# Attention scores from fp32r high and low parts in two 64-row halves of the array, instead of six bf16 products in 96 rows

## The chip, the cores and the metric

The kernel runs on one core of one Trainium2 chip. The metric is the device time of one execution in microseconds. The core's engines are TensorE (PE, whose weight loads the profile lists as PEld), VectorE (DVE), ScalarE (ACT), GpSimd (POOL) and SyncE (SP), which issues most of the DMAs.

## The reference

The input x has 2 sequences of 2048 tokens of width 256. It is normalised (layer norm), and from the result two things are computed: causal attention with 16 heads of width 16, and a mixture of 8 experts with two chosen per token, a capacity of 1024 and a small dense network for tokens that overflow.

```python
xn = _layernorm(x)
q, k, v = (split(xn @ W.T + b) for W, b in ((Wq, bq), (Wk, bk), (Wv, bv)))   # (b, h, t, 16)
q, k = apply_rope(q), apply_rope(k)
att = jnp.einsum('bhqd,bhkd->bhqk', q, k) / math.sqrt(16)
att = jax.nn.softmax(jnp.where(mask, att, -jnp.inf), axis=-1)
s = jnp.einsum('bhqk,bhkd->bhqd', att, v).reshape(b, t, d) @ Wo.T + bo
g = _silu(ffn(xn))
out = x + s * g
```

Everything is float32.

## The kernel before

The kernel has five parts in a fixed order, each a block in which every engine has its own instruction list, and the engines meet by semaphores. `normalise_route_project` normalises x, computes the routing, and then, in the projection, walks over 8 pairs of a 512-token chunk and a sequence half: it makes q and k (four pieces of 128 rows), rotates them, splits them, and writes them to DRAM, beside the values and the small dense network. `run_experts` computes the experts. `attend` is attention, with the mix of the experts' results on POOL beside it. `finish` projects the output.

**Splitting.** Products that need more than one pass are made from parts. Projections and experts use two fp32r parts, high and low, in three products (`three_products`, L82). For q and k the projection makes three bf16 parts: the first on ScalarE (`first`, L541), the rest on VectorE (L673), the second on ScalarE (`second`, L546), the third on POOL (L513). Each is stored by SP to its own DRAM tensor qk0, qk1 or qk2 (L473). POOL issues in between the 64 indirect sends of token rows to the experts' buffers (L507).

**Operands of attention.** `load_heads` lays the parts of q and k one above the other, 16 rows for each of the six pairs of parts in `PAIRS`, so that one product over 96 rows gives the score. For a group of four heads that is 24 loads of q and 6 of k. Rows 96 and 97 hold the negative row maximum (in two parts, `top_part`) beside rows of ones in k, so that a score product over 98 rows has the maximum already subtracted. The buffers of the first sequence lie in the memory that held the normalised x (`store` in the profile's names), those of the second are `qs` and `ks`.

**Order of attention.** There are 8 groups (4 sets of heads, 2 sequences), and every group has 40 steps. A step has a block of 512 queries and one of 128 keys. In a step TensorE issues, in this order: the maxima product of head 0 (L1436, 128 queries by up to 512 keys into `p_m`), the two score products of heads 0 and 1 (L1458, into `p_s`), maxima of head 1, scores of heads 2 and 3, maxima of head 2, the value product of the step two back (L1473, `p_y`, four heads in four strips of 32 columns), maxima of head 3. The maxima run 20 steps ahead (`LAG`) of the scores, into the next group where there is one. VectorE reduces each `p_m` (L1367), of which there are three banks, and ScalarE exponentiates each pair of heads of `p_s` (L1332). Where a block touches the diagonal, a product of the 128-row identity with a mask is added: L1439 for the maxima, L1461 for the scores. `STEPS` has the query block j and the key block k, with a score mask where k >= 4j; `MAXES` has the maxima, with a mask where c == j.

When the maxima of a block of 512 queries are complete, TensorE transposes them (L1446), VectorE splits them (L1382, L1383) and SP stores the two parts into rows 96 and 97 of q (`tops_in`, L1209). TensorE waits for this at the first step of each block. SP's list for a group is: load the heads and the values of the group after (`load`), store the maxima of block 2, store two blocks of y, store the maxima of block 3, of block 0 of the next group, y, of block 1 of the next group, y.

## Time and profile before

| what | value |
|---|---|
| time, median of 3 runs | 1600.92 us (1591.1 to 1600.93) |
| profiled execution | span 1603.7 us; nothing beside the span is shown for it |
| projection | 89 to 256 us |
| experts | 277 to 564 us |
| attention | 573 to 1533 us |
| output projection | the rest |

The table's stages are read from the first and last instructions of each part in the timeline. A row of a timeline merges neighbouring instructions of one form, and its time runs from the first start to the last end; the matmuls overlap, so the distance between starts is the rate, not their length.

### The profile page before, as it was taken

What the parts mean: (1) busy time and instruction counts of PE and PEld (TensorE: products, weight loads), DVE (VectorE), ACT (ScalarE), POOL (GpSimd) and SP (SyncE); (2) the same over time, 40 slices, a digit from 0 to 9 for tenths busy, and PEclk for the clock granted to TensorE, in tenths of its full rate; (3) what the DMA queues carried; (4) which work ended last, traced back from release to release, by engine and by line L of the source; (5) the groups of instructions that cost most, each with busy time, mean ns of one, the idle gap of its engine ahead of it and who ended that gap; (6) DMA issues with size and microseconds to landing.
All of it is one profiled execution on the core that took longest, in us unless ns stands there. A gap on an engine that the chain in (4) does not pass through costs nothing. (4 is left out here: it accounts for less than half of the span.)

```text
span 1603.7 us, 27331 instructions
## 1 busy us (share of the span) xinstructions
PE 1412.7 (88%) x8850; PEld 766.9 (48%) x8850; DVE 1085.9 (68%) x1961; ACT 809.0 (50%) x1070; POOL 527.5 (33%) x483
## 2 busy tenths in 40 slices
PE   2778884999999949999899999899998998999965
PEld 1457663888888912334333334333333333333244
DVE  7498784444444379878687788688787777878234
ACT  1235553444444301666565566565565665666831
POOL 3746666122111069899899200000000000000013
PEclk9679897999999966999899999999999999999987
DMA  8868886244326257316417206107008008000125
GB/s 284 297 245 270 274 275 231 93 124 135 108 92 91 41 185 109 97 48 105 100 52 112 62 9 87 40 8 103 26 8 120 8 8 124 20 8 25 34 94 203
DMA packets 139405, 174.52 MB, mean 109 GB/s; under 512 B 16593, under 2 KB 105042, under 8 KB 139026
## 3 DMA queue, kind: packets, MB, share of 16 engines
q1 hardware_dynamic: 131602, 151.97, 37.1%
q0 software_dynamic: 7680, 20.98, 4.7%
q8 instruction: 68, 1.11, 0.3%
q14 instruction: 55, 0.45, 0.1%
HBM read 96.88 MB, written 71.57 MB: 105 GB/s over the span
## 5 line engine op out<-in xcount | busy, mean ns | idle before, releaser
L1367 DVE TENSOR_REDUCE tops<-p_m 128x1 f32<-128x512 f32 (+3 forms) x1280 | 704.5, 602 | 175.3 <-PE p_m L1439 84.4
L1332 ACT ACTIVATE probs<-p_s 128x1024 f32<-128x1024 f32 (+3 forms) x640 | 545.3, 896 | 390.0 <-PE p_s L1458 200.6
L1473 PE MATMUL p_y<-probs,vs 128*32 128x512 f32 (+3 forms) x2560 | 300.7, 545 | 0.0
L1436 PE MATMUL p_m<-store 96*128 96x512 bf16 (+3 forms) x640 | 221.8, 379 | 47.0 <-DVE tops L1367 16.9
L1630 POOL TENSOR_TENSOR mix<-mix,x_kept 128x1024 f32<-128x1024 f32 x8 | 18.8, 2346 | 688.0 <-DVE mix L1623 688.0
L1436 PE MATMUL p_m<-ks,qs 96*128 96x512 bf16 (+3 forms) x640 | 209.8, 357 | 18.2 <-DMA qs<-top_part 15.2
L1458 PE MATMUL p_s<-store 98*128 98x512 bf16 (+3 forms) x640 | 182.8, 356 | 0.0
L1458 PE MATMUL p_s<-qs,ks 98*128 98x512 bf16 (+3 forms) x640 | 180.8, 355 | 1.5 <-ACT probs L1332 0.9
L1436 PEld LDWEIGHTS p_m<-store 96*128 96x128 bf16 x640 | 58.1, 99 | 214.8 <-DVE tops L1367 152.7
L1436 PEld LDWEIGHTS p_m<-ks,qs 96*128 96x128 bf16 x640 | 56.6, 98 | 179.4 <-DVE tops L1367 127.7
L952 DVE TENSOR_TENSOR hid_e<-p_eu,gelu_e 128x512 f32<-128x512 f32 x64 | 44.2, 691 | 118.4 <-ACT gelu_e L910 118.4
L1439 PE MATMUL p_m<-hide_q,ident_b 128*128 128x128 bf16 x512 | 115.5, 228 | 0.0
L1461 PE MATMUL p_s<-hide_k,ident_b 128*128 128x128 bf16 x512 | 103.0, 221 | 0.0
L1473 PEld LDWEIGHTS p_y<-probs,vs 128*32 128x32 f32 x2560 | 51.6, 108 | 96.5 <-issue 74.8
L1458 PEld LDWEIGHTS p_s<-qs,ks 98*128 98x128 bf16 x640 | 59.4, 99 | 59.1 <-ACT probs L1332 21.9
L910 ACT ACTIVATE gelu_e<-p_eg 128x512 f32<-128x512 f32 x64 | 38.3, 598 | 96.7 <-PE p_eu L82 96.7
L1458 PEld LDWEIGHTS p_s<-store 98*128 98x128 bf16 x640 | 61.0, 100 | 40.7 <-issue 5.1
L507 POOL DMA_INDIRECT xb<-store,send x64 | 70.8, 1106 | 25.9 <-issue 14.8
L82 PE MATMUL p_d<-w_h,hid_eh 128*128 128x256 f32 x256 | 72.8, 284 | 0.0
L82 PE MATMUL p_d<-w_h,hid_el 128*128 128x256 f32 x256 | 71.7, 280 | 0.0
L82 PE MATMUL p_d<-w_l,hid_eh 128*128 128x256 f32 x256 | 71.7, 280 | 0.0
L1284 POOL DMA_INDIRECT got<-ob,fetch x64 | 64.6, 1009 | 20.4 <-issue 9.7
(215 smaller groups left out, 2263.7 us busy)
## 6 DMA issues: line engine op xcount, KB each, us to landing
qk<-q_part SPq DMA_DIRECT2D x96, 128.0 KB, 2.2
xb<-zeros SPq DMA_DIRECT2D x8, 1024.0 KB, 6.1
v<-v_out SPq DMA_DIRECT2D x8, 1024.0 KB, 4.9
rows<-xb SPq DMA_DIRECT2D x8, 1024.0 KB, 7.4
ob<-e_out SPq DMA_DIRECT2D x8, 1024.0 KB, 5.5
vs<-v SPq DMA_DIRECT2D x8, 1024.0 KB, 17.7
yt<-y SPq DMA_DIRECT2D x32, 256.0 KB, 2.1
store<-qk SPq DMA_DIRECT2D x96, 64.0 KB
```

Source lines behind the costliest of these rows:

```text
L82: mm = pe.matmul(out, weights[a], moving[b], start=first and n == 0, stop=last and n == 2)
L507: nc.gpsimd.indirect_dma_start(a["xb"], bass.IndirectOffsetOnAxis(ap=send[:, k, t:t + 1], axis=0), xr_all[:, t, :], None).then_inc(sent, 16)
L910: s_.activation(gelu[n % 2][:], p_g[n % 2][:], ACT.Gelu).then_inc(gelu_ready, 1)
L952: v.tensor_tensor(hid[n % 2][:], p_u[n % 2][:], gelu[n % 2][:], ALU.mult).then_inc(hid_ready, 1)
L1284: nc.gpsimd.indirect_dma_start(got[k][t % 2][:], None, a["ob"], bass.IndirectOffsetOnAxis(ap=keep["fetch"][:, k, t:t + 1], axis=0)).then_i ...
L1332: s_.activation(probs[s % 3][:, 2 * r:2 * r + 2, 0:w], p_s[r][:, :, 0:w], ACT.Exp).then_inc(p_ready, 1)
L1367: v.tensor_reduce(tops[j % 2][:, h, t % TC, c:c + 1], p_m[unit[0] % MB][:, 0:w], AX.X, ALU.max).then_inc(max_read, 1)
L1436: mm = t_.matmul(out[:, 0:w], qs[bb][0:KS, j, h, (t % TC) * P:(t % TC + 1) * P], ks[bb][0:KS, h, c * CH:c * CH + w], start=True, stop=not ...
L1439: mm = t_.matmul(out[:, w - P:w], ident_b[:], hide_q[:], start=False, stop=True)
L1458: mm = t_.matmul(p_s[r][:, hh, 0:CH - skip], ks[b][:, h, k * P:(k + 1) * P], qs[b][:, j, h, skip:CH], start=True, stop=not diagonal)
L1461: mm = t_.matmul(p_s[r][:, hh, 0:P], ident_b[:], hide_k[:], start=False, stop=True)
L1473: mm = t_.matmul(p_y[h * R:(h + 1) * R, skip:CH], vs[b][:, k, h * R:(h + 1) * R], probs[s % 3][:, h, 0:CH - skip], start=(k == 0), stop=(s ...
```

## The change

q and k are split into two fp32r parts, high and low, instead of three bf16 parts. A score is now three products high by high, high by low and low by high, 48 rows, with the two rows of the maximum 50. Two heads lie one above the other: the even head of a pair in rows 0 to 49 of the array, the odd one in rows 64 to 113, each a product by itself over its own rows. The operands of a group take 12 loads. The maxima's parts are stored by 8 DMAs a block instead of 2. The order of a step stays as it was, except that the score masks of a pair stand behind both of its products. In the projection the second rounding on ScalarE and the subtraction on POOL are gone; VectorE writes the low part, and POOL waits for the high part between its sends. The first sequence's operands have a tensor of their own, allocated where `store` was once the projection is over; VectorE fills its rows of ones at the start of the experts.

```diff
--- before.py
+++ after.py
@@ -27,8 +27,11 @@
 F4 = F // 4
 KF = F // P
 SLOTS = E * CAP
-PAIRS = ((0, 0), (0, 1), (0, 2), (1, 0), (1, 1), (2, 0))
-KS = len(PAIRS) * HD
+HP = HG // 2
+HALF = P // 2
+Q_PARTS = ("h", "h", "l")
+K_PARTS = ("h", "l", "h")
+KS = len(Q_PARTS) * HD
 KM = KS + 2
 R = 2 * HD
 WW = 2 * KD * F + KF * D
...
@@ -392,8 +395,8 @@
         with_sin = [sb(f"with_sin{s}", [P, CH]) for s in range(2)]
         q = [sb(f"q{s}", [P, CH]) for s in range(2)]
-        q_rest = [sb(f"q_rest{s}", [P, CH]) for s in range(2)]
-        q_part = [[sb(f"q_part{m}{s}", [P, CH], BF16) for s in range(2)] for m in range(3)]
+        q_high = [sb(f"q_high{s}", [P, CH], F32R) for s in range(2)]
+        q_low = [sb(f"q_low{s}", [P, CH], F32R) for s in range(2)]
         fr_h = sb("fr_h", [P, KD, CH], F32R)
         fr_l = sb("fr_l", [P, KD, CH], F32R)
         gelu = sb("gelu", [P, CH])
...
@@ -464,14 +468,13 @@
                 for u in range(2):
                     tok = bass.ds(i * CH + u * T, CH)
-                    pairs = bass.ds(i * (CH // 2) + u * (T // 2), CH // 2)
                     for n in range(2 * KD):
                         w, k = divmod(n, KD)
                         piece = i * 8 + (4 * u + n + 1 + CREDIT)
-                        for m in range(3):
-                            sp.wait_ge(q_part_ready[m], piece)
-                            sp.dma_start(a[f"qk{m}"][w, k].rearrange("p (n two) -> p n two", two=2)[:, pairs],
-                                         q_part[m][n % 2][:].rearrange("p (n two) -> p n two", two=2)).then_inc(q_stored[m][n % 2], 16)
+                        sp.wait_ge(high_ready, piece)
+                        sp.dma_start(a["qkh"][w, k][:, tok], q_high[n % 2][:].bitcast(F32)).then_inc(high_stored[n % 2], 16)
+                        sp.wait_ge(low_ready, piece)
+                        sp.dma_start(a["qkl"][w, k][:, tok], q_low[n % 2][:].bitcast(F32)).then_inc(low_stored[n % 2], 16)
                     sp.wait_ge(v_kept, i * 4 + (2 * u + 2))
                     sp.dma_start(a["v"][tok, :].rearrange("(t p) c -> p t c", p=P),
                                  v_out[u][:].rearrange("p t h c -> p t (h c)")).then_inc(v_stored[u], 16)
...
@@ -507,16 +509,12 @@
                     nc.gpsimd.indirect_dma_start(
                         a["xb"], bass.IndirectOffsetOnAxis(ap=send[:, k, t:t + 1], axis=0), xr_all[:, t, :],
                         None).then_inc(sent, 16)
-                pool.wait_ge(q_part_ready[1], m + 1 + CREDIT)
-
-                pool.wait_ge(q_stored[2][m % 2], 16 * (m // 2) + CREDIT)
-                nc.gpsimd.tensor_tensor(q_part[2][m % 2][:], q_rest[m % 2][:], q_part[1][m % 2][:],
-                                        ALU.subtract).then_inc(q_part_ready[2], 1)
+                pool.wait_ge(high_ready, m + 1 + CREDIT)
             pool.wait_ge(sent, 16 * 2 * NT)
         @block.scalar
         def _(act):
-            open_up(act, qf_ready, q_part_ready[0], q_part_ready[1], down_kept)
+            open_up(act, qf_ready, high_ready, down_kept)
             s_ = nc.scalar
             act.wait_ge(ones_set, 2)
...
@@ -537,13 +535,8 @@
                     def first(n):
                         act.wait_ge(q_ready, i * 8 + (4 * u + n + 1))
-                        act.wait_ge(q_stored[0][n % 2], i * (16 * 4) + (16 * (2 * u + n // 2) + CREDIT))
-                        s_.copy(q_part[0][n % 2][:], q[n % 2][:]).then_inc(q_part_ready[0], 1)
-
-                    def second(n, u=u):
-                        act.wait_ge(q_rest_ready, i * 8 + (4 * u + n + 1 + CREDIT))
-                        act.wait_ge(q_stored[1][n % 2], i * (16 * 4) + (16 * (2 * u + n // 2) + CREDIT))
-                        s_.copy(q_part[1][n % 2][:], q_rest[n % 2][:]).then_inc(q_part_ready[1], 1)
+                        act.wait_ge(high_stored[n % 2], i * (16 * 4) + (16 * (2 * u + n // 2) + CREDIT))
+                        s_.copy(q_high[n % 2][:], q[n % 2][:]).then_inc(high_ready, 1)
                     def values(n):
                         act.wait_ge(v_made, i * 4 + (2 * u + n + 1))
...
@@ -663,15 +648,15 @@
                         st.mark(v.tensor_tensor(with_sin[n % 2][:], turned[n % 2][:], sin[:, pos], ALU.mult))
                         st.wait()
-                        dve.wait_ge(q_rest_ready, i * 8 + (4 * u + max(n - 1, 0) + CREDIT))
+                        dve.wait_ge(low_ready, i * 8 + (4 * u + max(n - 1, 0) + CREDIT))
                         v.tensor_tensor(q[n % 2][:], with_cos[n % 2][:], with_sin[n % 2][:], ALU.add).then_inc(q_ready, 1)
                     def rest(n):
-                        dve.wait_ge(q_part_ready[0], i * 8 + (4 * u + n + 1 + CREDIT))
-
-                        dve.wait_ge(q_part_ready[2], i * 8 + (4 * u + max(n - 1, 0) + CREDIT))
-                        v.tensor_tensor(q_rest[n % 2][:], q[n % 2][:], q_part[0][n % 2][:],
-                                        ALU.subtract).then_inc(q_rest_ready, 1)
+                        dve.wait_ge(high_ready, i * 8 + (4 * u + n + 1 + CREDIT))
+
+                        dve.wait_ge(low_stored[n % 2], i * (16 * 4) + (16 * (2 * u + n // 2) + CREDIT))
+                        v.tensor_tensor(q_low[n % 2][:], q[n % 2][:], q_high[n % 2][:].bitcast(F32),
+                                        ALU.subtract).then_inc(low_ready, 1)
                     dve.wait_ge(gu_made, i * 2 + (u + CREDIT))
                     for k in range(KD):
...
@@ -855,6 +841,7 @@
             def pair(i, left):
                 if left == 2:
+                    sp.wait_ge(ones_rows, 2)
                     load_heads(sp, a, keep["heads"], keep["heads_loaded"], 0, 0, 0)
                 for u in range(2):
                     if u + 2 < left:
...
@@ -939,6 +926,8 @@
                                                  in1=xt_h[c][:, k].bitcast(F32), op0=ALU.mult, op1=ALU.subtract)
                 ins.then_inc(xt_low, 1)
+            for e in range(2):
+                v.memset(keep["heads"][1][e * HALF + R:(e + 1) * HALF].bitcast(F32), 1.0).then_inc(ones_rows, 1)
             for c in range(RC):
                 rows_low(0, 0, c)
...
@@ -1017,17 +1006,14 @@
 def load_heads(sp, a, into, sem, i, hg, b):
-    for w, dst in enumerate(into):
-        for n, pair in enumerate(PAIRS):
-            src = a[f"qk{pair[w]}"][w].rearrange("k p n -> (k p) n")
+    for w, (dst, parts) in enumerate(zip(into, (Q_PARTS, K_PARTS))):
+        for n, part in enumerate(parts):
+            src = a[f"qk{part}"][w].rearrange("k p n -> (k p) n")
             src = src[bass.ds(i * (HG * HD) + hg * (HG * HD), HG * HD), b * T:(b + 1) * T]
-            src = src.rearrange("(h d) n -> d h n", d=HD)
-            if w == 1:
-                sp.dma_start(dst[n * HD:(n + 1) * HD], src).then_inc(sem, 16)
-            else:
-
-                for c in range(CPB):
-                    sp.dma_start(dst[n * HD:(n + 1) * HD, c], src[:, :, c * CH:(c + 1) * CH]).then_inc(sem, 16)
+            src = src.rearrange("(p e d) n -> e d p n", e=2, d=HD)
+            for e in range(2):
+                first = e * HALF + n * HD
+                sp.dma_start(dst[first:first + HD].bitcast(F32), src[e]).then_inc(sem, 16)
 def late_in(sp, a, sums, b, sem):
...
@@ -1088,13 +1074,13 @@
         UNITS = HG * S + CPB
         q0, k0 = keep["heads"]
-        qs = [q0, sb("qs1", [KM, CPB, HG, CH], BF16)]
-        ks = [k0, sb("ks1", [KM, HG, T], BF16)]
+        qs = [q0, sb("qs1", [P, HP, T], F32R)]
+        ks = [k0, sb("ks1", [P, HP, T], F32R)]
         vs = [sb(f"vs{b}", [P, T // P, HG * R]) for b in range(B)]
         probs = [sb(f"probs{r}", [P, HG, CH]) for r in range(3)]
         tops = [sb(f"tops{r}", [P, HG, TC, CPB]) for r in range(2)]
         neg_top = [sb(f"neg_top{r}", [P, P]) for r in range(2)]
-        top_part = [[sb(f"top_part{m}{r}", [HG * TC, P], BF16) for r in range(2)] for m in range(2)]
+        top_part = [[sb(f"top_part{m}{r}", [HG * TC, P], F32R) for r in range(2)] for m in range(2)]
         ident_f = sb("ident_f", [P, P])
         ident_b = sb("ident_b", [P, P], BF16)
         hide_q = sb("hide_q", [P, P], BF16)
...
@@ -1206,8 +1196,11 @@
                 sp.wait_ge(max_read, value)
                 for m in range(2):
-                    sp.dma_start(qs[b][KS + m:KS + m + 1, j].rearrange("o h (t n) -> o (h t) n", t=TC),
-                                 top_part[m][j % 2][:]).then_inc(top_stored[j], 16)
+                    for h in range(HG):
+                        p, top = half(h)
+                        row, first = top + KS + m, (h % 2 * HP + p) * TC
+                        sp.dma_start(qs[b][row:row + 1, p, j * CH:(j + 1) * CH].bitcast(F32).rearrange("o (t n) -> o t n", t=TC),
+                                     top_part[m][j % 2][first:first + TC].bitcast(F32)).then_inc(top_stored[j], 16)
             def y_out(i, b, j):
                 sp.wait_ge(y_ready, count(i, b, CPB, j + 1, CREDIT))
...
@@ -1237,6 +1230,7 @@
             def group(i, b, follows, last):
                 if follows:
+                    sp.wait_ge(rows_set, 4)
                     sp.wait_ge(pv_done, count(i, b, S, 0, CREDIT))
                     load(i, b, 1 - b)
                 if last:
...
@@ -1272,7 +1266,8 @@
         @block.gpsimd
         def _(pool):
-            for n, (rows, what) in enumerate([(t[:], 0.0) for t in neg_top] + [(ks[b][KS:KM], 1.0) for b in range(B)]):
+            for n, (rows, what) in enumerate([(t[:], 0.0) for t in neg_top]
+                                             + [(ks[1][e * HALF + R:(e + 1) * HALF].bitcast(F32), 1.0) for e in range(2)]):
                 nc.gpsimd.memset(rows, what).then_inc(rows_set, 1)
                 pool.wait_ge(rows_set, n + 1)
             st = Steps(pool, mix_steps)
...
@@ -1364,7 +1359,7 @@
                 w = min(CH, (t + 1) * P - c * CH)
                 for h in range(HG):
                     dve.wait_ge(max_made, value(i, b, unit[0] + 1))
-                    v.tensor_reduce(tops[j % 2][:, h, t % TC, c:c + 1], p_m[unit[0] % MB][:, 0:w], AX.X, ALU.max
+                    v.tensor_reduce(tops[j % 2][:, h % 2 * HP + h // 2, t % TC, c:c + 1], p_m[unit[0] % MB][:, 0:w], AX.X, ALU.max
                                     ).then_inc(max_read, 1)
                     unit[0] += 1
                 if n in ENDS:
...
@@ -1433,7 +1429,9 @@
                 diagonal = c == j
                 bank_free(i, b)
                 out = p_m[unit[0] % MB]
-                mm = t_.matmul(out[:, 0:w], qs[bb][0:KS, j, h, (t % TC) * P:(t % TC + 1) * P], ks[bb][0:KS, h, c * CH:c * CH + w],
+                p, top = half(h)
+                rows = slice(top, top + KS)
+                mm = t_.matmul(out[:, 0:w], qs[bb][rows, p, t * P:(t + 1) * P], ks[bb][rows, p, c * CH:c * CH + w],
                                start=True, stop=not diagonal)
                 if diagonal:
                     mm = t_.matmul(out[:, w - P:w], ident_b[:], hide_q[:], start=False, stop=True)
...
@@ -1446,21 +1444,22 @@
                 t_.transpose(p_m[unit[0] % MB][:, 0:P], neg_top[j % 2][:], ident_f[:]).then_inc(max_made, 1)
                 unit[0] += 1
-            def scores(i, b, s, h):
+            def scores(i, b, s, r):
                 j, k = STEPS[s]
-                r, hh = divmod(h, 2)
                 skip = P * max(k - TC * j, 0)
                 diagonal = k >= TC * j
-                if hh == 0:
-
-                    pe.wait_ge(p_ready, count(i, b, 2 * S, 2 * (s - 1) + r + 1 if b or s else 0, CREDIT))
-                mm = t_.matmul(p_s[r][:, hh, 0:CH - skip], ks[b][:, h, k * P:(k + 1) * P],
-                               qs[b][:, j, h, skip:CH], start=True, stop=not diagonal)
+
+                pe.wait_ge(p_ready, count(i, b, 2 * S, 2 * (s - 1) + r + 1 if b or s else 0, CREDIT))
+                for hh in range(2):
+                    p, top = half(2 * r + hh)
+                    rows = slice(top, top + KM)
+                    mm = t_.matmul(p_s[r][:, hh, 0:CH - skip], ks[b][rows, p, k * P:(k + 1) * P],
+                                   qs[b][rows, p, j * CH + skip:(j + 1) * CH], start=True, stop=not diagonal)
                 if diagonal:
-                    mm = t_.matmul(p_s[r][:, hh, 0:P], ident_b[:], hide_k[:], start=False, stop=True)
-                if hh == 1:
-                    mm.then_inc(s_made, 1)
+                    for hh in range(2):
+                        mm = t_.matmul(p_s[r][:, hh, 0:P], ident_b[:], hide_k[:], start=False, stop=True)
+                mm.then_inc(s_made, 1)
             def values(i, b, s):
                 j, k = STEPS[s]
...
@@ -1499,11 +1498,9 @@
                     if leads:
                         maxima(i, b, n, bb, 0)
                     scores(i, b, s, 0)
-                    scores(i, b, s, 1)
                     if leads:
                         maxima(i, b, n, bb, 1)
-                    scores(i, b, s, 2)
-                    scores(i, b, s, 3)
+                    scores(i, b, s, 1)
                     if leads:
                         maxima(i, b, n, bb, 2)
                     if s == 2:
...
@@ -1642,15 +1639,14 @@
             "fits": sb("fits", [P, NT]), "fetch": sb("fetch", [P, 2, NT], I32),
         }
-        keep["store"] = sb("store", [P, NT * D])
-        half = NT * D // 2
-        q, k = (keep["store"][0:KM, n * half:(n + 1) * half].bitcast(BF16) for n in range(2))
-        keep["heads"] = [q.rearrange("p (c h n) -> p c h n", c=CPB, h=HG), k.rearrange("p (h n) -> p h n", h=HG)]
         keep["heads_loaded"] = ctx.enter_context(nc.semaphore("heads_loaded"))
         with ExitStack() as early:
             keep["w_first"] = early.enter_context(nc.sbuf_tensor("w_first", [P, WW], F32))
             keep["w_first_loaded"] = early.enter_context(nc.semaphore("w_first_loaded"))
-            normalise_route_project(nc, a, keep)
+            with ExitStack() as front:
+                keep["store"] = front.enter_context(nc.sbuf_tensor("store", [P, NT * D], F32, side="right"))
+                normalise_route_project(nc, a, keep)
+            keep["heads"] = [ctx.enter_context(nc.sbuf_tensor(name, [P, HP, T], F32R, side="right")) for name in ("qs0", "ks0")]
             run_experts(nc, a, keep)
         keep["wo"], keep["bo"] = sb("wo", [P, KD, D]), sb("bo", [P, D])
```

## Rows read from the trace of the kernel before

**Rows 1.** The page: busy time, share of the span and instructions of each engine.

```profile
PE 1412.7 (88%) x8850; PEld 766.9 (48%) x8850; DVE 1085.9 (68%) x1961; ACT 809.0 (50%) x1070; POOL 527.5 (33%) x483
```

**Rows 2.** Windows: stretch, length, busy us (instructions) by engine, granted clock, DMA share, GB/s.

```profile
100.00:200.00 100.00, 84.93 (x417) 69.33 (x416) 81.66 (x131) 53.34 (x96) 66.24 (x57) 0.90 0.75 251
...
892.40:1009.00 116.60, 110.56 (x773) 42.81 (x773) 90.57 (x172) 69.91 (x84) 1.06 (x2) 0.97 0.30 47
975.00:1009.00 34.00, 29.48 (x220) 12.31 (x217) 26.89 (x50) 18.82 (x25) 0.00 (x0) 1.00 0.95 140
1009.00:1092.40 83.40, 80.26 (x548) 29.87 (x549) 63.15 (x121) 51.18 (x59) 0.00 (x0) 0.96 0.03 12
```

**Rows 3.** Timeline of TensorE, a full step: start, us, engine, line, out<-in, count.

```profile
1143.75 1.06 PE L1473 MATMUL p_y<-probs,vs 128*32 128x512 f32 x8
...
1145.19 0.60 PE L1458 MATMUL p_s<-store 98*128 98x512 bf16 x2
...
1146.28 0.38 PE L1436 MATMUL p_m<-store 96*128 96x512 bf16 x1
1146.59 1.06 PE L1473 MATMUL p_y<-probs,vs 128*32 128x512 f32 x8
```

**Rows 4.** Timeline of VectorE in the same step, idle time and releaser in brackets.

```profile
1145.17 2.48 DVE L1367 TENSOR_REDUCE tops<-p_m 128x1 f32<-128x512 f32 x4 [0.35 <-PE p_m L1436]
```

**Rows 5.** Timeline of TensorE, a step in which both kinds of mask occur.

```profile
1155.21 1.06 PE L1473 MATMUL p_y<-probs,vs 128*32 128x512 f32 x8
...
1156.72 0.22 PE L1461 MATMUL p_s<-hide_k,ident_b 128*128 128x128 bf16 x1
1156.78 0.27 PE L1458 MATMUL p_s<-store 98*128 98x256 bf16 x1
...
1157.83 0.64 PE L1473 MATMUL p_y<-probs,vs 128*32 128x512 f32 x4
```

**Rows 6.** Groups by form, TensorE: count, busy us, mean ns, idle before.

```profile
L1436 PE MATMUL p_m<-store 96*128 96x512 bf16 x448 | 173.6, 413 | 17.0 <-DMA store<-top_part 14.1 <-DVE tops L1367 2.6
...
L1439 PE MATMUL p_m<-hide_q,ident_b 128*128 128x128 bf16 x512 | 115.5, 228 | 0.0
L1461 PE MATMUL p_s<-hide_k,ident_b 128*128 128x128 bf16 x512 | 103.0, 221 | 0.0
...
L82 PE MATMUL p_eg<-xt_h,w_h 128*128 128x512 f32 x128 | 51.0, 398 | 0.0
```

**Rows 7.** Waits of TensorE in attention: us in total, times, longest.

```profile
PE p_m L1436 <- DMA qs<-top_part: 15.2, 3, 6.5
PE p_m L1436 <- DMA store<-top_part: 14.1, 3, 6.9
```

**Rows 8.** Timeline of TensorE at the third row block of a group.

```profile
1008.96 0.61 PE L1436 MATMUL p_m<-ks,qs 96*128 96x512 bf16 x1 [4.12 <-DMA qs<-top_part]
```

**Rows 9.** Timeline of SP's queue (SPq) in that group, and of one later store.

```profile
975.21 12.60 SPq L1030 DMA_DIRECT2D store<-qk  x24
...
991.46 12.80 SPq L1209 DMA_DIRECT2D qs<-top_part  x2
...
1420.64 1.14 SPq L1209 DMA_DIRECT2D qs<-top_part  x2
```

**Rows 10.** Timeline of TensorE around the value bias in the projection.

```profile
229.71 0.28 PE L82 MATMUL p_vd<-wqkv_l,xh_in 128*128 128x256 f32 x1
229.83 0.28 PE L82 MATMUL p_vd<-wqkv_h,xl_in 128*128 128x256 f32 x1
230.03 0.38 PE L750 MATMUL p_vd<-bv_h,ones_rowr 1*128 1x256 f32 x1
...
230.69 0.28 PE L82 MATMUL p_vd<-wqkv_l,xh_in 128*128 128x256 f32 x1
```

**Rows 11.** Waits in the projection: us in total, times, longest.

```profile
PE p_vd L82 <- ACT v_out L551: 18.1, 6, 4.4
```

**Rows 12.** Waits of TensorE over the whole span.

```profile
PE p_t L976 <- DMA nw<-in_normw: 21.1, 1, 21.1
```

37 lines of the change are left out of this document (17 added, 20 removed).

## The prediction, made before the changed kernel was run

> **What bounds the kernel now.** I read the page's busy line first: over the span TensorE is busy 88%, VectorE 68% [rows 1]. Then windows by stage [rows 2]: the projection (100 to 200 us) shares its time among TensorE (84.9), VectorE (81.7) and the DMA queues (0.75); one attention group (892.4 to 1009) takes 116.6 us with TensorE busy 110.6, VectorE 90.6 and ScalarE 69.9. There are eight such groups, 40 steps each, so attention decides.
>
> A full step in the order of TensorE's instructions [rows 3]: p_y starts at 1143.75 and again at 1146.59, so a step takes 2.84 us. The bf16 512-column products follow each other at 0.218 us (1146.28 less 1145.19 holds five starts); eight make 1.74. The p_y block spends 2 x 512 columns at 2.4 GHz, 0.85 (p_y in two passes of four column strips at once). 2.84 - 1.74 - 0.85 leaves 0.25 us, all around p_y: 0.09 between the end of the last p_m stream and p_y, the rest after it. VectorE works 2.48 and waits 0.35 in the same step [rows 4]. TensorE's stream is the bound and VectorE is next, close behind. A step with both diagonals confirms it: 1155.21 to 1157.83 is 2.62 us without a stop, the masks among them at 0.06 (1156.72 to 1156.78) [rows 5]. The mask products (ident_b) are 512 for p_m and 512 for p_s [rows 6]: by eight groups and four heads, 16 of a group's 40 steps carry a p_m mask and 16 a p_s mask. Laid against each other by the two step lists, a lag of 20 steps apart, 8 steps have both, 8 only the p_m mask, 8 only the p_s mask and 16 none.
>
> One more stop stands in each group: TensorE waits for the row maxima at the third row block [rows 7], 29.3 us in six waits, and starts again slowly (the product after it takes 0.61 us where the same form takes 0.38 to 0.41 [rows 6, 8]; the granted clock of a group is 0.97, not 1.00 [rows 2]). SP explains it: 30 head loads, then the 1 MB value load, and behind that the 4 KB store of the maxima blocks its queue for 12.8 us [rows 9]. From the group's start to that point takes 34 us at 95% DMA share [rows 2], whatever TensorE does.
>
> **The products themselves.** An fp32r product of 512 columns lasts 398 ns in the experts, the bf16 one of p_m 413 [rows 6], so at full width I take 0.218 for both. A narrow one may not: fp32r products of 256 columns start 0.118 apart [rows 10], and that is the least I allow, since none here is narrower; 128 bf16 columns take 0.06 [rows 5]. The two step lists hold 256 such products: **+15 us** (0 if the load hides).
>
> **The two halves.** Heads alternate between rows 0-49 and rows 64-113. If the halves work at once, as the four strips of p_y do, the second of a pair starts at most 0.118 [rows 10] after the first, and saves 0.10. In a step without masks the eight products chain through both halves (p_m below, p_m above, p_s above, p_s below, and so on), four times 0.218 and three times 0.118, 1.23 us for 1.74; but VectorE's 2.48 then binds, so at most 0.36 is gained of 2.84, and less where a step is already at VectorE's pace; I take 0.25 for 121 such steps (7 x 16, and 9 in the last group): **-30 us**. In 179 led steps with a mask only the two p_s pairs can overlap, 0.20: **-36 us**. The lower bound on the saving is none, since no row here shows two row halves at once.
>
> **The price of changing the shape of the array.** This is where I expect the change to lose. Before, p_m, p_s and both masks all use the full height, and only p_y changes shape, twice a step for 0.25, 0.125 a change. After it, each mask (128 rows) stands between half-height products. What would 128 rows, few rows, 128 rows cost? The value bias does just that with 1-row weights: from 229.83 to 230.69 four 256-column products take 0.86 us, where four in a row take 0.47 (0.118 each) [rows 10]; the first bias product starts 0.20 after the product ahead of it instead of 0.118. That is 0.195 a change. A change into a bf16 mask has the short load, and one back into half height the fp32r one, so the mean lies between: I take **0.16**, with 0.125 and 0.195 as the nearest bounds, and 0 as the far one.
>
> The Trainium skill, "TensorEngine Tiling (Array Packing)", Key Properties, says that changing the tiling mode, not just the tile, drains the engine; the bias rows agree for another pair of modes, and no run here yet shows the 64-row mode. Were the drain nothing, the sum would lose its largest term, which is the first rival.
>
> The count: a step with a p_m mask has M0, mask, p_s pair, M1, mask, p_s pair, M2, mask, p_y, M3, mask, next M0: nine changes where two were, seven more. A p_s mask adds two per pair, four more. Per led group 16 x 7 + 16 x 4 = 176; seven groups 1232; the last group, led for half of it, 74 + 32 = 106. 1338 x 0.16 = **+214 us**. Steps with masks are TensorE's already [rows 5], so nothing hides it. After p_y the first load is an fp32r one; by the growth of the narrow product above I take 0.05, in 179 steps: **+9 us**.
>
> **The maxima wait.** In the first 12 steps of a group 60 changes add 9.6 us, so TensorE reaches the third row block after the loads are done, and the wait with its slow restart goes: **-35 us** (29.3 [rows 7], and 0.2 us for each of the first few products: about 1 us each). What is late next is nothing; TensorE simply is the bound there too. If TensorE were faster instead, the wait would stay: head loads are 12 issues for 30 but carry the same 3 MB to 16 partitions at a time. The store of the maxima becomes 8 issues for 2, at 0.57 each on SP (two of them are 1.14 [rows 9]): 3.4 us later for each of 32 turns. Behind it queue only the y stores and the next heads' loads, whose readers are over 10 us away; at the fourth row block about 4 slow steps cover it. With the forecast, nothing; if TensorE is fast, 3.5 per group.
>
> **The projection.** ScalarE loses 32 second roundings, and with them TensorE's 18.1 us of waiting for v_out [rows 11] shrink. POOL loses its 32 subtractions and keeps the sends, which wait now for the high part, an earlier one. SP stores two parts for three. Against it, bytes to DRAM grow from 384 to 512 KB a piece, 4 MB in all, in a stage with a DMA share of 0.75 at 251 GB/s [rows 2]: 16 us if the queues bound it alone. Bounds +16 and -18; I take **-8 us**, as TensorE waits for ScalarE there and not for a DMA. Two fills of 32 x 4096 values on VectorE before the experts hide behind the 21.1 us wait for their rows [rows 12]; without that cover some 10 us, by VectorE's 0.62 us for 512 values [rows 4]. The fills of ones on POOL stand before work that ends 600 us ahead of the kernel. The 20 steps of maxima ahead of attention are VectorE's at 0.62 a product [rows 4]; a mask with two changes makes TensorE's unit 0.6: **+3 us**, bounds 0 and 8.
>
> **Sum:** 15 - 30 - 36 + 214 + 9 - 35 - 8 + 3 = +132 on the profiled execution, whose span of 1603.7 is all the time shown for it and stands 2.8 us over the median of three runs, 1600.92. So 1735.7 - 2.8, **1733 us**. With 0.125 a change it is 1686, with 0.195 it is 1780.
>
> **Rivals.**
> *Faster: changes of height cost nothing.* TensorE then falls under VectorE everywhere. A group is its first 34 us, which the DMA holds, and VectorE's 63.2 us in the remaining 83.4 [rows 2] with 3 to 4 us of gaps at the p_y blocks: 101 for 117, so -112 over seven groups, -5 in the last, -8 in the projection: 1476. The later maxima stores give back up to 24: **1476 to 1500**. For it: the four strips of p_y do overlap, and TensorE is the bound. Against: the bias rows.
> The Trainium skill, "TensorE: Matmul & The Clock Gate", Part 3, reports 3.07 times the rate from four row tiles of 32 rows; by that the pairs would nearly double TensorE's rate, and with free changes this rival's time would follow. No row here shows row tiles at work.
> *No difference:* if the loads are drawn ahead of a change after all, it costs about 0.07, 94 us, and the overlaps (66) and the projection, with the maxima wait left as it is, cancel it with the loads: about **1600**.
> *Slower still: the halves do not overlap.* The -66 is gone: **about 1800**. For it: no row shows row halves at once; against: different strips of columns do run at once.
> *The change does not do what it says* (50 rows are run as the full height): no changes, no overlap, 15 + 9 + 3 - 8 gives about **1620**. A mask 0.06 instead of 0.2 us behind a narrow product tells it apart.
>
> **Chances.** Forecast 0.48 (1670 to 1785); no overlap 0.09; run as full height 0.05; cancels 0.08; free changes 0.30. The rows on which the forecast rests are of another mode with one row, which is why the faster case keeps so much. The range must reach into it: **1480 to 1785** leaves out the no-overlap case and part of the faster one. The forecast's own range is 1670 to 1785. About 1% is what a measurement of this kernel can tell from no change: faster 0.31, same 0.07, slower 0.62.
>
> **What would show it.** The step without masks falls from 2.84 to about 2.5 and VectorE stops waiting there; the step at [rows 5] grows from 2.62 to above 4; the mask product starts 0.15 us or more after the half-height one has run out. p_s pairs start 0.1 apart. The wait of TensorE on top_part vanishes. I am wrong if masks follow half-height products at 0.06; then VectorE is busy over 85% in a group, and the top_part wait is as long as now or longer.

## The result, and the profile after

The changed kernel takes **2005.99 us** (median of four runs, 1955.28 to 2054.89); the kernel before, run beside it, 1598.29. Its four executions spread from 1955 us at a mean granted clock of 0.76 to 2055 at 0.70, and ratios with their intervals, here and below, are taken from the faster executions alone (here 1955.28 and 1970.12). The ratio is 1.228, 95% interval 1.220 to 1.235. Forecast were 1733 us and 1480 to 1785. The profiled execution has a span of 1968.3 us, against 1603.7 before. The sign was right, the size was not: the rise between the two spans, 364.6 us, is 2.8 times the forecast 132.

The page of the kernel after, TensorE's busy time and its granted clock in 40 slices:

```profile
PE 1829.5 (93%) x8850; PEld 958.4 (49%) x8850; DVE 1102.4 (56%) x1963; ACT 805.0 (41%) x1038; POOL 476.5 (24%) x451
...
PEclk9599989999955569678567758756555985685788
```

The same 8850 matmuls are busy 1829.5 us where they were busy 1412.7 [rows 1]. VectorE (1102.4) and ScalarE (805.0) are within 2% of what they were, so nothing but TensorE explains the rise. The second line of the fence, the clock, is the new thing. From slice 14 to the end of attention the granted clock wanders between 0.5 and 0.9; before, a group of attention had 0.97 [rows 2]. Windows of the kernel after (columns as in [rows 2]): the experts, the whole of attention, its slowest group, a stretch of one group.

```profile
260.00:542.00 282.00, 282.00 (x1650) 247.88 (x1650) 117.09 (x158) 126.15 (x196) 52.14 (x14) 0.99 0.35 95
623.00:1898.00 1275.00, 1262.92 (x6007) 509.45 (x6003) 704.55 (x1282) 564.39 (x665) 228.62 (x263) 0.67 0.22 38
1253.00:1446.00 193.00, 189.71 (x777) 74.44 (x780) 95.28 (x174) 71.90 (x84) 0.00 (x0) 0.56 0.18 29
1080.00:1095.00 15.00, 15.00 (x101) 6.08 (x99) 9.70 (x19) 8.26 (x10) 0.00 (x0) 1.00 0.01 1
```

The experts run at 0.99. Attention takes 1275 us instead of 899 and runs at a mean of 0.67. The clock has two levels, 1.2 and 2.4 GHz, so 0.67 means about two thirds of the time at the lower: 829 of the 1275 us by the clock's own record, against 48 of 899 before. The changed kernel isn't short of work there: TensorE is busy in 189.7 of the slowest group's 193 us. It works, most of the time at half speed. The full groups do the same work in 151 us (clock 0.76) to 193 us (0.56), the longer the lower their clock.

At 2.4 GHz single steps look as forecast. Timeline of TensorE after, where the clock rises: a step without masks at 1.2 GHz (1011.56 to 1015.72), one in which the clock rises halfway, and one with the maxima's masks at 2.4 GHz (columns as in [rows 3]).

```profile
1011.56 1.94 PE L1472 MATMUL p_y<-probs,vs 128*32 128x512 f32 x8
...
1015.72 1.93 PE L1472 MATMUL p_y<-probs,vs 128*32 128x512 f32 x8
...
1019.59 1.07 PE L1472 MATMUL p_y<-probs,vs 128*32 128x512 f32 x8
...
1021.52 0.40 PE L1434 MATMUL p_m<-ks,qs 48*128 48x512 f32 x1
1021.85 0.23 PE L1437 MATMUL p_m<-hide_q,ident_b 128*128 128x128 bf16 x1
1022.01 0.50 PE L1457 MATMUL p_s<-qs,ks 50*128 50x512 f32 x2
...
1022.83 1.07 PE L1472 MATMUL p_y<-probs,vs 128*32 128x512 f32 x8
```

The p_y block, which the change does not touch, takes 1.94 us at the low clock and 1.07 at the high one: everything in the stretch slows down, not only the new products. The mask starts at 1021.85, 0.33 us behind the start of a half-height product whose 512 columns last 0.218, so 0.11 is the change into full height. The pair behind it starts 0.16 after a mask of 0.06: 0.10 back, and the pair itself lasts 0.50 where one that follows a product lasts 0.40 (e3 below), 0.10 more for its weight loads. So 0.11 in and 0.20 back, and the mean is near the 0.16 of the forecast.

Timeline after: a step with both kinds of mask at 2.4 GHz (1031.09 to 1035.22) and one at 1.2 GHz (858.55 to 865.33), both with the widths of [rows 5].

```profile
858.55 1.94 PE L1472 MATMUL p_y<-probs,vs 128*32 128x512 f32 x8
...
865.33 1.94 PE L1472 MATMUL p_y<-probs,vs 128*32 128x512 f32 x8
...
1031.09 1.06 PE L1472 MATMUL p_y<-probs,vs 128*32 128x512 f32 x8
...
1035.22 1.07 PE L1472 MATMUL p_y<-probs,vs 128*32 128x512 f32 x8
```

4.13 us where [rows 5] had 2.62: "above 4" was the sign named. At the low clock it is 6.78. If for each of the 40 steps of a group (from one p_y block to the next) the shortest of its times in groups 2 to 7 is taken, a group sums to 135 us. The forecast was 135 too (116.6, and 137 us of attention terms over seven and a half groups). That they agree is in part luck. Eight of the 40 steps, the first seven and the one across the group's end, ran wholly or in part at 1.2 GHz in each of these groups, so the 135 holds low clock. The other 32, all at 2.4 GHz, sum to 93.3 us where the kernel before without its maxima wait (e10 below) has 83.0, 10 us more; the forecast's own terms give some 17 for them (an estimate: 131 of a group's 176 changes at 0.16, less the overlaps). **So the costs of the steps were forecast nearly right, if anything too high, and the clock at which the steps run was left out.**

What TensorE waits for after: the row maxima, which cost 29.3 us in [rows 7], are down to the 0.8 us at the end of the row below (by form, columns as in [rows 6]), and two waits ahead of attention (the second fence, columns as in [rows 7]) have shrunk too.

```profile
L1457 PE MATMUL p_s<-qs,ks 50*128 50x512 f32 x896 | 305.4, 592 | 3.1 <-ACT probs L1327 2.2 <-DMA qs<-top_part 0.8
```

```profile
PE p_t L965 <- DMA nw<-in_normw: 16.0, 1, 16.0
...
PE p_vd L85 <- ACT v_out L544: 10.3, 5, 2.7
```

### The profile page after: what moved, and what is told of

Its sections match the earlier page's. It is cut to its first block and busy times, and to the rows that moved or that the text cites. A ratio compares the mean times of both kernels' runs of the same rounds, so it can differ in the third digit from the quotient of the medians.

```text
span 1968.3 us, 27079 instructions
## 1 busy us (share of the span) xinstructions
PE 1829.5 (93%) x8850; PEld 958.4 (49%) x8850; DVE 1102.4 (56%) x1963; ACT 805.0 (41%) x1038; POOL 476.5 (24%) x451
## 5 line engine op out<-in xcount | busy, mean ns | idle before, releaser
L1362 DVE TENSOR_REDUCE tops<-p_m 128x1 f32<-128x512 f32 (+3 forms) x1280 | 734.5, 606 | 543.0 <-PE p_m L1437 308.6
L1434 PE MATMUL p_m<-ks,qs 48*128 48x512 f32 (+3 forms) x1280 | 636.8, 591 | 23.5 <-DMA hide_k<-in_hide_before_row 9.0
L1434 PEld LDWEIGHTS p_m<-ks,qs 48*128 48x128 f32 x1280 | 277.5, 252 | 442.7 <-DVE tops L1362 224.6
L1472 PE MATMUL p_y<-probs,vs 128*32 128x512 f32 (+3 forms) x2560 | 420.6, 744 | 0.0
L1457 PE MATMUL p_s<-qs,ks 50*128 50x512 f32 (+3 forms) x1280 | 416.4, 545 | 3.1 <-ACT probs L1327 2.2
L1457 PEld LDWEIGHTS p_s<-qs,ks 50*128 50x128 f32 x1280 | 201.4, 253 | 50.9 <-ACT probs L1327 19.6
L1437 PEld LDWEIGHTS p_m<-hide_q,ident_b 128*128 128x128 bf16 x512 | 51.4, 100 | 140.9 <-issue 128.4
L1461 PEld LDWEIGHTS p_s<-hide_k,ident_b 128*128 128x128 bf16 x512 | 31.6, 104 | 75.3 <-issue 68.2
L1297 POOL TENSOR_SCALAR part<-got,cw 128x256 f32<-128x256 f32 x64 | 58.5, 924 | 8.4 <-DMA got<-ob,fetch 8.4
L945 DVE TENSOR_TENSOR hid_el<-hid_e,hid_eh 128x512 fp32r<-128x512 f32 x64 | 56.4, 881 | 0.7
```

Of the source, the lines that this page charges most:

```text
L945: v.tensor_tensor(hid_l[c][:, f], hid[(n - 1) % 2][:], hid_h[c][:, f].bitcast(F32), ALU.subtract).then_inc(hid_low, 1)
L1297: st.mark(g.tensor_scalar(part[k][:], got[k][t % 2][:], cw[:, 2 + k, t:t + 1], None, ALU.mult))
L1362: v.tensor_reduce(tops[j % 2][:, h % 2 * HP + h // 2, t % TC, c:c + 1], p_m[unit[0] % MB][:, 0:w], AX.X, ALU.max).then_inc(max_read, 1)
L1434: mm = t_.matmul(out[:, 0:w], qs[bb][rows, p, t * P:(t + 1) * P], ks[bb][rows, p, c * CH:c * CH + w], start=True, stop=not diagonal)
L1437: mm = t_.matmul(out[:, w - P:w], ident_b[:], hide_q[:], start=False, stop=True)
L1457: mm = t_.matmul(p_s[r][:, hh, 0:CH - skip], ks[b][rows, p, k * P:(k + 1) * P], qs[b][rows, p, j * CH + skip:(j + 1) * CH], start=True, st ...
```

## The theories

**The changes.** Each change of height empties the array, 1338 of them put a hole of 0.1 us beside every mask, and such an array is given the low clock. **The type.** fp32r products of few rows are slow by themselves, or draw the low clock. **The height.** A product over 48 or 50 rows leaves most of the array at rest; alone it draws the low clock, and two at once, one in each half, mostly do not. By this theory the changes matter twice, by their own time and because they part the pairs. The eleven experiments tell these apart. The letters in the expectations belong to each experiment; the height was not among the theories when the first four were written down.

## The experiments

**e1: the changed kernel without mask products.**

```
-    mm = t_.matmul(out[:, w - P:w], ident_b[:], hide_q[:], ...)
-    for hh in range(2): mm = t_.matmul(p_s[r][:, hh, 0:P], ident_b[:], hide_k[:], ...)
```

> The changed kernel without its mask products (the output is not causal inside the diagonal blocks). No change between half and full height is left, only those around p_y. Theory A (the changes of height cost 0.16 us each and also bring the granted clock down): the granted clock in attention is back at 0.93 or more, a group takes about 101 us by VectorE and the maxima store, and the time is 1470 to 1530 us. Rival B (half-height fp32r products by themselves keep the clock low, the changes cost only themselves): 214 us of changes go, but the clock in attention stays under 0.8 and the time is over 1650 us.

Measured: 1591.34 us, ratio 0.993 (0.989 to 0.996). Attention as a window:

```profile
602.00:1519.00 917.00, 868.83 (x5047) 373.05 (x5039) 674.16 (x1282) 549.76 (x665) 243.01 (x279) 0.82 0.29 55
```

Taking out 1024 masks and their changes gives back 379 us (spans of 1968.3 and 1589.5), but the clock is still 0.82, at 1.2 GHz in 338 of the 917 us. So the masks aren't the whole cause: neither theory had this.

**e2: the kernel before, with the same number of changes.** Each mask becomes two bf16 products over 64 rows in one half. The score products keep their full height, so the changes stand where the changed kernel has them.

```
-    mm = t_.matmul(out[:, w - P:w], ident_b[:], hide_q[:], start=False, stop=True)
+    mm = masked(out[:, w - P:w], hide_qh, h % 2)
...
+    for s in range(2):
+        mm = t_.matmul(out, ident_h[e * 64:(e + 1) * 64, s], hide[e * 64:(e + 1) * 64, s], ...)
```

> The kernel before, all products bf16 at 96 and 98 rows as they were, but each mask made by two products over 64 rows of one half instead of one over 128, the score masks of a pair behind both products. This puts the 1338 changes of height into the kernel before and nothing else but 1024 more narrow products of 0.06 us (61 us). Theory A: the changes cost 0.14 to 0.16 us each (about 200 us, less 35 for the maxima wait), and the granted clock in attention falls to about 0.7 as in the changed kernel: 1950 to 2150 us. Rival B (it is the half-height fp32r products that bring the clock down): the clock stays above 0.93 and the time is 1780 to 1850 us. If changes of height cost nothing, 1600 to 1660.

Measured: 1750.23 us, ratio 1.089 (1.084 to 1.094).

```profile
654.00:1678.00 1024.00, 1010.26 (x6983) 329.67 (x6975) 701.12 (x1282) 560.82 (x665) 227.54 (x262) 0.98 0.25 47
```

The same 1338 changes, and the clock stays at 0.98. The changes alone are out as its cause; the rival had the clock right, and put the time somewhat too high. The time gives an estimate of the price of a change in bf16: 147 us slower than the kernel before beside it, less 61 for 1024 more products of 0.06, plus about 35 for the maxima wait that went, by 1338: 0.09 us.

**e3: the changed kernel with each mask in its head's own half**, as two bf16 products over 64 rows. The only changes of height left are those at p_y, as in the kernel before.

```
-    mm = t_.matmul(out[:, w - P:w], ident_b[:], hide_q[:], start=False, stop=True)
+    mm = masked(out[:, w - P:w], hide_qh, h % 2)
...
-    mm = t_.matmul(p_s[r][:, hh, 0:P], ident_b[:], hide_k[:], start=False, stop=True)
+    mm = masked(p_s[r][:, hh, 0:P], hide_kh, hh)
```

> The changed kernel with every mask made by two bf16 products over the 64 rows of its head's own half, so that only p_y changes the shape of the array. Theory A: 1338 changes go, 1024 narrow products of 0.06 us come (some beside the other half), the granted clock in attention is 0.93 or more, and the time is 1490 to 1570 us, faster than the kernel before. Rival B: the clock in attention stays under 0.8 and the time is 1680 to 1850 us.

Measured: 1582.5 us, ratio 0.984 (0.980 to 0.989): far below the changed kernel, and 1.6% below the kernel before. Neither theory's range holds it: the time is over the first one's 1570 and the clock, 0.91, under its 0.93. Its attention, and a full step of it:

```profile
610.00:1514.00 904.00, 869.28 (x6979) 426.76 (x6975) 673.29 (x1282) 552.98 (x665) 246.74 (x283) 0.91 0.31 56
```

```profile
1001.12 1.06 PE L1485 MATMUL p_y<-probs,vs 128*32 128x512 f32 x8
1002.11 0.50 PE L1447 MATMUL p_m<-ks,qs 48*128 48x512 f32 x2
1002.45 0.40 PE L1470 MATMUL p_s<-qs,ks 50*128 50x512 f32 x2
...
1003.82 1.06 PE L1485 MATMUL p_y<-probs,vs 128*32 128x512 f32 x8
```

Two p_s products of 512 columns together last 0.40 us, which is what one lasts: both halves stream at once, the second starting within a hundredth of a microsecond of the first. The Trainium skill, "TensorE: Matmul & The Clock Gate", Part 3, tells of such overlap between row tiles, for four of 32 rows; for two of 64 this row agrees. Yet the step is 2.70 us for 2.84 in [rows 3], because VectorE is next: its reductions take 2.48 [rows 4], and it waits 0.22 in this step. At 1.2 GHz the kernel is in 166 of 904 us, not in 829 of 1275.

**e4: only the maxima's masks in the halves**, the scores' masks full height. 64 of the 176 changes a group are left.

```
-    mm = masked(p_s[r][:, hh, 0:P], hide_kh, hh)
+    mm = t_.matmul(p_s[r][:, hh, 0:P], ident_b[:], hide_k[:], start=False, stop=True)
```

> As the run before, but only the masks of the maxima are made in halves; the score masks stay at full height, so that 64 changes a group are left of 176 (about 512 + a few in all, 82 us at 0.16). Theory A: between the two, 1600 to 1750 us, with a granted clock in attention between 0.75 and 0.95. Rival B: the clock as low as in the changed kernel, time 1800 to 1900 us.

Measured: 1668.68 us (1651 to 1685).

```profile
609.00:1589.00 980.00, 960.82 (x6475) 443.22 (x6471) 682.09 (x1282) 558.37 (x665) 245.23 (x282) 0.88 0.27 51
```

Inside the range of its first theory, and between e3 and the changed kernel in all things, changes, low clock (242 of 980 us) and time, but far nearer to e3. By the spans (1583.5, 1659.3 and 1968.3) the changes of the scores' masks, rather over a third of all, cost 76 us, and those of the maxima's masks 309. That is no fixed price per change. Whether it is because the loss steepens with the number of changes, or because a mask of the maxima stands between products that are alone anyway, these two runs can't tell.

**e5: e3 with all four heads in the lower half.** The same products, rows and masks, no changes, but no two of them at once.

```
-    return h // 2, h % 2 * HALF
+    return h // 2, 0
```

Two heads read the same operand here, so the values differ; the number and shape of the products don't.

> As the kernel with all masks in halves (1582 us), but all four heads use the rows 0 to 49, so that no two products run at once (the scores are then of wrong heads: rows 64 to 113 are read by nobody). TensorE's stream is then the bound again, 8 products of 0.22 us and p_y in a step, with never more than half of the array's rows in a score product. Theory C (the granted clock falls when the array has little work in it over time, and a lone half-height product is little work): the clock in attention falls under 0.8, 1850 to 2100 us. Rival D (only the time in which TensorE has a product counts, whatever its height): the clock stays above 0.93 and the time is 1630 to 1700 us, by 61 us of extra mask products and the loads.

Measured: 2504.17 us, ratio 1.567 (1.558 to 1.575).

```profile
612.00:2431.00 1819.00, 1813.63 (x6979) 949.15 (x6975) 735.19 (x1281) 584.70 (x665) 236.83 (x272) 0.50 0.15 27
```

This is beyond what any theory had put down (1850 to 2100 us for the third). TensorE is busy 1813.6 of 1819 us, there are no added changes, and the clock is 0.50 from one end of attention to the other. What this row shows is a clock that is not raised: it was low already in the stretch ahead of attention, where TensorE has waits, as it is for most of that stretch in every version. A fall without a wait is in the changed kernel. Windows: e5 ahead of attention, then two neighbouring stretches of the changed kernel.

```profile
545.00:612.00 67.00, 62.69 (x225) 39.29 (x225) 54.41 (x101) 4.86 (x6) 45.44 (x49) 0.50 0.70 149
```

```profile
1340.00:1357.00 17.00, 16.93 (x99) 7.48 (x97) 10.15 (x22) 8.43 (x10) 0.00 (x0) 1.00 0.01 3
1357.00:1527.00 170.00, 170.00 (x662) 66.14 (x663) 82.52 (x147) 61.53 (x73) 0.00 (x0) 0.50 0.21 32
```

In the attention of the kernel before the clock falls seven times, each time behind a pause of TensorE of 3.3 to 6.9 us. In that of the changed kernel it falls 13 times, ten of them with no pause over 0.1 us in the three steps ahead; the second fence has one, followed by 170 us at 1.2 GHz without a stop. The Trainium skill, "TensorE: Matmul & The Clock Gate", Part 1, "HAM oscillation", has the clock fall where the matmuls wait for transfers; the kernel before agrees with its seven pauses, those ten falls do not, and the measurement decides.

**e6: the changed kernel over all 128 rows.** fp32r products at full height, no halves, no changes; rows 50 to 63 of each half hold zeros, and the maximum isn't subtracted (the exponent is scaled by 0.01).

```
-    rows = slice(top, top + KS)
+    rows = slice(0, P)
```

> The changed kernel with every score product over all 128 rows, fp32r, masks at full height as they were (each product then sums two heads, the row maximum is not subtracted, and the exponent is scaled so that it stays finite). It keeps the data type, the loads and the stores of the changed kernel and takes out both the halves and the changes of height. Both theories: the clock is as before (above 0.92) and the time is 1600 to 1650 us, the kernel before plus at most 15 us for narrow fp32r products and 9 us behind p_y. If fp32r itself were the cause, over 1700 us.

Measured: 1655.37 us, ratio 1.035 (1.030 to 1.040), 5 us over the range.

```profile
615.00:1583.00 968.00, 945.25 (x6003) 507.00 (x6003) 689.75 (x1282) 557.20 (x665) 238.62 (x273) 0.99 0.29 52
```

With the full height the same type runs at 0.99. What remains is fp32r's own cost, 57 us, although the maxima wait is gone as well and the projection is the faster one.

**e7 and e8: the store of the maxima ahead of the head loads**, in e3 and in the kernel before. e3 still had the maxima wait, 17.2 us. The store stands behind the next heads' loads in SP's queue [rows 9], so one line moves:

```
+    tops_in(b, 2, ...)
     if follows:
         ...
         load(i, b, 1 - b)
-    tops_in(b, 2, ...)
```

> The kernel with all masks in halves, and SP's list of a group turned round: the maxima of the third block are stored before the loads of the next group, not behind them. The waits on top_part at the third block (17 us in all, one or more a group) should go, and with them the stretches of low clock behind them: 1530 to 1565 us. If the wait is only replaced by one on the loads at step 20, no gain: 1575 to 1590 us.

> The kernel before with the same turn of SP's list and nothing else, as the control for the run before. The six waits of 29.3 us and about 1 us of low clock behind each go: 1560 to 1575 us. It says whether a gain of the other run belongs to the halves or only to the order of the stores.

Measured: e7 1580.24 us, ratio 0.990 (0.984 to 0.996); e8 1583.12, ratio 0.990 (0.986 to 0.994), both against 1598.58. Both miss the ranges of a gain (1530 to 1565 and 1560 to 1575); e7 lies in that of no gain. Set against the kernel before beside it, e7 gains nothing over e3 (0.990 for 0.984), and e8 1%. A seventh execution of e8, left out of its ratio, took 2018.85 us at a mean clock of 0.65 where the other six took 1579 to 1590 at 0.93 to 0.94. It left no trace, so why the clock of a kernel with products of 96 and 98 rows was low there stays open. The waits on top_part at the third block are gone in both, and the gain is given back, in whole or in part, at one place. The kernel before with the store first: VectorE at that place, with its wait in brackets, and then SP's queue.

```profile
1311.85 0.42 DVE L1367 TENSOR_REDUCE tops<-p_m 128x1 f32<-128x256 f32 x1 [0.50 <-PE p_m L1439]
1330.95 3.35 DVE L1403 RECIPROCAL early_inv<-early_sums 96x512 f32<-96x512 f32 x1 [18.68 <-DMA early_sums<-yt]
```

```profile
1294.37 1.16 SPq L1209 DMA_DIRECT2D store<-top_part  x2
1295.57 11.37 SPq L1030 DMA_DIRECT2D qs<-qk  x24
...
1310.33 17.64 SPq L1228 DMA_DIRECT2D early_sums<-yt  x12
```

In the last-but-one turn the sums of the earlier heads are now issued last, behind 30 head loads, and hold SP for 17.6 us. VectorE waits 18.7 us for them and TensorE for VectorE's banks (21.0 us at most). In e7 VectorE's wait is 16.7. The wait was not removed but moved.

**e9 and e10: the same with the sums' loads also ahead of the head loads**, again in both kernels.

```
     tops_in(b, 2, ...)
+    if last and b == 0: sums_in_early()
     if follows:
```

> The kernel with masks in the heads' own halves, with three things of SP's queue in a new order in each group: the store of the maxima of the third row block first, then (last group only) the loads of the first sums, then the loads of the next heads. Theory A (the stall of some 20 us that the store-first version showed in the last-but-one turn is only the sums' loads queued behind the head loads): that stall goes, no new one comes, and the time is the store-first version's less about 20: 1550 to 1568 us, the granted clock as there (about 0.90). Rival B (VectorE waits there for something else, such as the bytes of the loads themselves): the stall stays within 3 us of its 20, and the time stays at 1575 to 1590.

> The kernel before, with the same order of SP's queue: store of the maxima, then the loads of the first sums (last group), then the next heads. Theory A: the store-first version of before (1583) less its 21 us stall: 1555 to 1570 us. If so, the halves with masks of their own height are worth within 1% of nothing against a kernel before that has the same queue order, and what the changed kernel could have gained was the queue's order, not the halves. Rival B: the stall stays, 1578 to 1590. Rival C: the two kernels differ by more than 1%, for the halves, once the queue no longer stops either: this one over 1570 with the other under 1555.

Measured: e9 **1564.56** us, ratio 0.978 (0.974 to 0.982); e10 **1569.84**, ratio 0.982 (0.977 to 0.987), against 1598.09. SP's queue in e10 at that place:

```profile
1300.16 1.16 SPq L1209 DMA_DIRECT2D store<-top_part  x2
1301.43 4.16 SPq L1228 DMA_DIRECT2D early_sums<-yt  x12
1305.63 11.11 SPq L1030 DMA_DIRECT2D qs<-qk  x24
```

The sums go out in 4.2 us, and VectorE's wait for them isn't among the waits any more. Theory A of both expectations holds, at the upper end of its ranges. Attention in e9 and then in e10:

```profile
608.00:1499.50 891.50, 870.47 (x6979) 426.56 (x6975) 672.50 (x1282) 553.43 (x665) 243.78 (x280) 0.91 0.33 58
```

```profile
634.00:1496.00 862.00, 847.10 (x6011) 326.03 (x6007) 676.55 (x1283) 553.07 (x665) 234.44 (x270) 0.99 0.33 59
```

These two rows split the change. Attention starts 26 us earlier in e9 (608 for 634). Of that the projection, which stores two parts for three, gives 17 (it ends at 238 us for 255), the experts' shorter wait for their rows 5, and the 20 steps of maxima ahead of attention 9 (45 us for 54 from the first maxima product to the first score product), less some 4 between the experts and these steps. Within attention the halves lose 29.5 us, at 0.91 for 0.99. How much of that is the clock, the sixth group shows, where e9's is high, and the fourth, where it is lower. Windows from a group's first score product to the next group's: e9, then e10.

```profile
942.50:1060.20 117.70, 113.81 (x901) 57.28 (x901) 89.83 (x172) 70.48 (x85) 0.00 (x0) 0.88 0.31 49
1176.50:1286.20 109.70, 108.48 (x902) 54.26 (x902) 89.54 (x172) 70.02 (x85) 0.00 (x0) 0.95 0.32 50
```

```profile
956.80:1068.00 111.20, 107.64 (x774) 42.33 (x773) 90.05 (x172) 70.11 (x85) 0.00 (x0) 0.99 0.32 52
1178.60:1286.90 108.30, 107.49 (x775) 42.30 (x774) 90.05 (x172) 69.90 (x85) 0.00 (x0) 1.00 0.32 50
```

With the shortest time of each step, as above, a group is 106.2 us in e9 and 108.2 in e10. So even with masks of their own height the halves would gain 2 us a group at the high clock, and by the clock that they get they lose more. What makes e9 as a whole no slower comes from ahead of attention, and the intervals of e9 and e10 overlap.

**e11: the kernel before with its bf16 score products over 48 rows**, the first three of the six pairs of parts, and the masks in that half. The other pairs and the maxima are left out, and the exponent is scaled by 0.01.

```
-    qs[bb][0:KS, j, h, ...], ks[bb][0:KS, h, ...]
+    qs[bb][0:48, j, h, ...], ks[bb][0:48, h, ...]
```

> The kernel before with its score products in bf16 over 48 rows only (the high parts alone: the low parts and the maxima are left out, and the exponent is scaled by 0.01), its masks as two bf16 products in the same 64-row half, so that attention has no change of height except at p_y and no pairs. Theory A (it is the few rows at work that bring TensorE's clock down, whatever the type): the clock falls as with all heads of the changed kernel in one half, to 0.60 to 0.70, and the time is 2100 to 2500 us. Rival B (it is fp32r over few rows, or the changed kernel's fp32r products in one half alone): the clock stays at 0.90 or more, and the time is 1590 to 1680 us. Rival C (only the share of low-height products among p_y's full array counts, so something between): clock 0.7 to 0.9, 1700 to 2100 us.

Measured: 2323.03 us (2272.4 to 2353.44), against 1598.09 for the kernel before: inside the first theory's range of time, with the clock still under its 0.60.

```profile
641.00:2224.00 1583.00, 1573.84 (x6971) 562.53 (x6971) 725.47 (x1281) 580.93 (x665) 232.73 (x268) 0.53 0.17 31
```

The same columns in the score products, half the rows, bf16, not one change of height more, and the clock is 0.53 instead of 0.99: 1477 of 1583 us at 1.2 GHz. The type is out as the cause of the clock: it is the height. Whether the chip goes by the rows at work or by the use of one 64-row half is not separated; two halves at once have a far higher clock (e3), so the halves as such are not the cause.

**Taken together** (mean granted clock in attention):

| | no added changes | masks between |
|---|---|---|
| products of 96 rows or more | before 0.97, e6 0.99 | e2 0.98 |
| products of 48 or 50 rows, two at once | e3 0.91, e9 0.91, e1 0.82 | e4 0.88, after 0.67 |
| products of 48 or 50 rows, one at a time | e5 0.50, e11 0.53 | not run |

Down the columns the clock falls, in both. Along the first row it does not move. In the second row it falls with the number of changes, but for e1. Shown is that with low products one at a time TensorE stays at the low clock though it never waits (e5), that in the changed kernel the clock falls without a pause ahead of it, and that changes of height bring this only together with low products (e2). That they do so by parting the pairs and by the holes is argued from the timeline (between two masks a p_m product stands alone, and the next mask starts 0.33 us behind its start), not shown apart. And one row stays unexplained: e1, without masks, has a lower clock than e3, which has more work for the array in the same steps. That fits the height theory's direction, since e3's masks fill what e1 leaves empty (868.8 busy us in 917 for 869.3 in 904), but nothing here tests it. Not explained either is e8's execution at a clock of 0.65.

## Why the prediction was wrong

**The step that failed: the sum was made at one clock.** Every duration in it came from rows at 2.4 GHz, and the sum gave each the same clock after the change. The granted clock was read only as a dip at the maxima wait [rows 2, 8], a sign of idle time. It was not asked what the clock would be when the array is given 50 rows for 96. Attention came out at 1275 us. The forecast's terms put it at 899 + 15 - 30 - 36 + 214 + 9 - 35 = 1036, so 239 us are missing, against 232.6 on the whole span (1968.3 less 1735.7). The steps that ran at the high clock cost no more than forecast (10 us a group over e10 for some 17), so none of the 239 is left for them: it is the clock, 829 us at 1.2 GHz.

**No rival had it either.** All four moved terms of the same sum, so the range's upper end, 1785, was the forecast's own bound on the price of a change. A case "the clock falls in attention" would have had a price from the profile: a group's 110 busy us take up to twice as long.

**The price of a change**, 0.16: holds. 0.11 into the mask, and 0.10 back with 0.10 more for the loads of the pair; 0.09 in bf16 (e2, an estimate). The value bias, though of another mode, was a good model. The Trainium skill, "TensorEngine Tiling (Array Packing)", Key Properties, says a change of mode drains the engine; the 0.11 between a product's last column and the mask agrees.

**The halves overlap**: right, and better than forecast: pairs start together instead of 0.118 apart, so a pair saves about 0.22 us and not 0.10. That is why the steps at the high clock came out below the sum. VectorE is next, as forecast; the step of e3 is 2.70 for the 2.59 forecast.

**fp32r at +15 and +9**: too small. e6 has neither halves nor added changes, and its attention is 968 us for e10's 862 at the same clock, 106 in 320 steps. Even the step of [rows 3] takes 3.04 us for 2.84. Groups of weight loads by form, e6 and then e10:

```profile
L1436 PEld LDWEIGHTS p_m<-ks,qs 128*128 128x128 f32 x1280 | 240.4, 197 | 291.2 <-DVE tops L1364 239.5 <-issue 18.6 <-DMA hide_k<-in_hide_before_row 9.0
```

```profile
L1438 PEld LDWEIGHTS p_m<-ks,qs 96*128 96x128 bf16 x640 | 56.2, 97 | 161.5 <-DVE tops L1369 127.3 <-issue 3.2 <-DVE top_part L1385 2.2
```

An fp32r load takes 197 ns where a bf16 one takes 97. A product of 512 columns (218 ns) can just hide one, a mask of 60 ns or a narrow product can't; the forecast allowed for the narrow products alone. That this is all of the 106 us is argued, not shown. In the changed kernel the better overlap made up for it.

**The maxima wait** of TensorE: 29.3 to 0.8, as forecast. That it "would stay" were TensorE faster is borne out in part by e3's 17.2 us.

**The projection** at -8: the sign and the wait were right (18.1 to 10.3), the size was not. It ends at 239 us for 256, so -17, near the bound of -18; the experts' wait for their rows shrank too (21.1 to 16.0). The maxima ahead of attention took 5 us more, for +3 (59.4 us for 54.5 to the first score product). The first p_y starts 12 us earlier, at 622.3 for 634.0.

**The chances.** 0.62 was put on slower, the right side, but 0.30 on free changes was too much beside the value bias rows, which had measured a change directly.

## What to carry to other kernels

Before a product is cut to fewer rows of the array, its time has to be worked out at both clocks: here products of 48 or 50 rows, one at a time and back to back, ran at 1.2 GHz for all of attention (e5) or 93% of it (e11). Two at a time on two halves had 2.4 GHz for 63 to 82% of it (e1, e3), and with full-height masks among them for 35% (the changed kernel). If halves are used, everything among them, masks included, should have the same height. And a store that waits behind loads in one queue is worth moving, if what it then displaces is looked at as well: the queue's order alone gave the kernel before 1.8%, as much as the best form of the halves gave without it (1.6%).
